# Local attention written out: shift by transposes, 64-row scores, rotation shared with GpSimd

## The chip, the cores and the metric

The kernel runs on one core of a Trainium2 chip. A core has a tensor engine (PE; its weight loads are listed as PEld), VectorE (DVE), ScalarE (ACT), GpSimd (POOL) and a queue engine (SP) that issues DMAs. The engines run their own instruction lists and wait for one another through semaphores. The metric is the device time of one execution in microseconds; a comparison uses the median of several executions.

## The reference

The program is a stack of twelve stages on a tensor x of 4 sequences, 512 tokens and 128 features (2048 tokens, 16 tiles of 128 tokens). Two of the twelve, the fourth and the sixth, are the "local" stage that the change rewrites. Each of them runs this layer twice (WINDOW 64, 8 heads of 64):

```
def _layer(x, wqkv, qs, ksc, wo, lg, lb, w1, b1, w2, b2):
    h = shift_token(x)            # features 64..127 come from the token before
    q, k, v = split(h @ wqkv)     # 128 -> 3 * 512
    q = l2norm(q) * qs; k = l2norm(k) * ksc
    q, k = rotary_xpos(q, k)      # q*cos + rotate_half(q)*sin, scaled
    o = local_attention(q, k, v)  # a token sees itself and up to 64 tokens before it
    x = x + o @ wo
    h = layernorm(shift_token(x)) * lg + lb
    a, g = split(h @ w1 + b1)
    return x + (a * gelu(g)) @ w2 + b2
```

## The kernel before

All of x lies in SBUF as 16 tiles of 128 tokens by 128 features; `y` is the stage's running copy. Per layer there are four parts, one after another, each of them a pipeline over the 16 tiles in which every engine has its own written order.

*Token shift.* `xn` gets features 0 to 63 by a VectorE copy and features 64 to 127 by five DMAs from `y` that move them down one partition (L2312, L2315). This is done twice per layer: ahead of the projection and ahead of the norm of the feed-forward part. TensorE then transposes `xn` (L162) and ScalarE copies the transposes into `xT`.

*Projection and rotation, per tile t.* TensorE projects tile t+3 (L2342, three matmuls of 512 columns). ScalarE squares (L2498), copies q and k (L2500), copies v (L2501) and takes the roots of the sums (L2506). VectorE sums the squares (L2615), clips and inverts (L2621, L2623), scales q and k by the norms (L2626), makes the half-swapped sine product `swp` (L2633, two instructions) and the cosine product `qr` (L2635). TensorE turns the tile: eight 128x128 blocks, each the sum of two matmuls against the identity, one from `qr` and one from `swp` (L2356). ScalarE copies the result into `qT` and `kT` (L2517). ScalarE's order in step t is: square, copies and root for tiles t+2 and t+1, then the wait for the turn of tile t and its two copies. VectorE's order in step t is: sum of squares of tile t+1, then the whole rotation of tile t.

*Attention, per half tile u (four heads).* TensorE turns probabilities (L2396), makes scores (L2379, queries masked to one head so that all 128 rows are used), multiplies by values (L2409, L2413), and once per tile turns the output (L2423) and projects it (L2429). VectorE takes score minus maximum (L2673), copies half of the turned probabilities (L2685), divides (L2691, L2693), adds to `y` (L2700), and masks queries (L2657). ScalarE does the exponentials (L2537) and the other copies. The loop runs once per sequence of four tiles; at the end of each sequence the last tile's output is turned, projected and added before the next sequence starts.

*Feed-forward.* Norm, transposes, two matmuls per step (L2461), gelu (L2576), product (L2747), and the second matmul (L2470), in a loop over two pairs of 512-token groups.

Of the kernel before, what the change touches and what calls it, by code (L numbers as in the profile page):

```python
# [16 lines left out]
ALU = mybir.AluOpType  # L17
# [19 lines left out]
        "values", "gelu_turned", "att_projected", "lf_projected", "lf_values",  # L37
        "lf_out_projected", "lf_scores", "lf_down", "lf_turned", "probs_turned", "scores"],
    "vector": [
        "heads_done", "lf_rotated", "lf_out", "lf_added", "lf_probs_copied_dve",  # L40
        "lf_hidden", "lf_ffn_added", "s4_kernel", "att_added", "maxima", "probs_copied"],
    "scalar": [
        "probs", "lf_kept", "lf_keys", "lf_probs", "lf_probs_copied_act", "lf_out_copied"],
# [2186 lines left out]
HALVES = 2 * TPG  # L2230


def local_layout(k):
# [12 lines left out]
    b["half"] = a.take(2)  # L2246
# [8 lines left out]
    b["hs"] = a.take(TPG, P)  # L2255
# [6 lines left out]
    b["qm"] = a.take(2, HEADSL, P)  # L2262
# [13 lines left out]
def local_sync(k, sp, m, n, ln):  # L2276
# [4 lines left out]
    sp.dma_start(b["half"], k.ins["a0_mask"]).then_inc(once, 16)  # L2281
    sp.dma_start(b["cos"], k.ins["lf_cos"]).then_inc(once, 16)
    sp.dma_start(b["sin"], k.ins["lf_sin"]).then_inc(once, 16)
    low, high = slice(0, DIM // 2), slice(DIM // 2, DIM)
    for layer in range(LAYERS):
# [11 lines left out]
        for part in range(2):  # L2297
            if part:

                sp.wait_ge(k.sem("lf_cleared"), n + 1)  # L2300
                with sp.Fori(0, TILES // 2) as i:
                    for s in range(2):
                        hold(k, sp, "lf_kept", ll * TILES + i * 2 + (s + LEAD))
                        hold(k, sp, "lf_values", 2 * ll * TILES + i * 4 + (2 * s - 2 + LEAD))
                        src = b["v"].rearrange("p t d -> p (t d)")[WINDOW:P, bass.ds(i * (2 * INNER) + s * INNER, INNER)]
                        sp.dma_start(b["early"][0:WINDOW, s, :, 0:HDL],
                                     src.rearrange("p (a h d) -> p a h d", h=2, d=HDL)[:, :, 0, :])\
                            .then_inc(k.sem(f"lf_early{s}"), 16)

            sp.wait_ge(k.sem("lf_y_ready"), 2 * ll + part + 1)  # L2310
            moved = k.sem("lf_shifted")
# [6 lines left out]
def sequences(eng, sequence):  # L2318

    with eng.Fori(0, BATCH - 1) as bt:  # L2320
        sequence(bt, False)
    sequence(BATCH - 1, True)


SHIFTS = 16 * (1 + BATCH)


def local_pe(k, pe, m, n, ln):
    b = local_layout(k)
    for layer in range(LAYERS):  # L2330
        ll = n * LAYERS + layer
        pe.wait_ge(k.sem("lf_halves_joined"), 2 * ll + 1)
        pe.wait_ge(k.sem("lf_shifted"), SHIFTS * (2 * ll + 1))
        transpose_pe(k, pe, k.xn)
        pe.wait_ge(k.sem("xT_ready"), (k.xt_calls[m] + 2 * layer + 1) * GROUPS)
        pe.wait_ge(k.sem("lf_weights"), 32 * (ll + 1))

        def project(tile, t):
            pe.wait_ge(k.sem("lf_staged"), tile + (t + 1))
            pe.wait_ge(k.sem("lf_kept"), tile + (t - 1 + LEAD))  # L2340
            for part in range(3):
                o = pe.matmul(k.ps[:, 3 * (t % 2) + part, :], b["hs"][:, t % TPG, :], b["wqkv"][:, part, :],  # L2342
                              start=True, stop=True)
            o.then_inc(k.sem("lf_projected"), 1)

        def sequence(bt, last):
            tile = ll * TILES + bt * TPG
            for t in range(TPG):
                if t + 3 < TPG or not last:
                    project(tile, t + 3)  # L2350
                pe.wait_ge(k.sem("lf_rotated"), tile + (t + 1 + LEAD))
                pe.wait_ge(k.sem("lf_keys"), tile + (t + LEAD))
                for c in range(2 * PAIRS):

                    for part in ("qr", "swp"):
                        o = pe.matmul(k.ps[:, 6 + c // PAIRS, c % PAIRS * P:(c % PAIRS + 1) * P],  # L2356
                                      b[part][:, t % 2, c * P:(c + 1) * P], k.ident[:, :],
                                      start=(part == "qr"), stop=(part == "swp"))
                o.then_inc(k.sem("lf_turned"), 1)

        for t in range(3):
            project(ll * TILES, t)
        sequences(pe, sequence)

        pe.wait_ge(k.sem("lf_keys"), LEAD + (ll + 1) * TILES)
        pe.wait_ge(k.sem("lf_ffn_weights"), 80 * (ll + 1))

        def scores(bt, u):

            at, tile, t = ll * BATCH * HALVES + bt * HALVES, ll * TILES + bt * TPG, u // 2  # L2370
            if u % 2 == 0:
                pe.wait_ge(k.sem("lf_queries_masked"), tile + (t + 1))
            if u >= 2:
                pe.wait_ge(k.sem("lf_maxima"), at + (u - 1))
            for h in range(4):
                head = 4 * (u % 2) + h

                for to, key, keys in (((0, P, P), (P, P - WINDOW, WINDOW)) if h % 2 == 0 else ((SEEN, P - WINDOW, SEEN),)):
                    o = pe.matmul(k.ps[:, 2 * (u % 2) + h // 2, to:to + keys], b["qm"][:, t % 2, head, :],  # L2379
                                  b["kT"].rearrange("p a c -> p (a c)")  # L2380
                                  [:, bass.ds(bt * SEQ + (head // 2 * (P + TOKENS) + t * P + key), keys)],
                                  start=True, stop=True)
            o.then_inc(k.sem("lf_scores"), 1)

        def sequence(bt, last):
            at, tile = ll * BATCH * HALVES + bt * HALVES, ll * TILES + bt * TPG

            def turn(u):
                pe.wait_ge(k.sem("lf_probs"), at + (u + 1 + LEAD))
                pe.wait_ge(k.sem("lf_probs_copied_act"), at + (u + LEAD))  # L2390
                pe.wait_ge(k.sem("lf_probs_copied_dve"), at + (u + LEAD))
                for pair in range(2):

                    heads = b["p"][:, u % 2, 2 * pair:2 * pair + 2, :].rearrange("p h c -> p (h c)")
                    for c, first in enumerate((P, 0, 2 * SEEN - P)):
                        o = pe.transpose(k.ps[:, 4 + pair, c * P:(c + 1) * P], heads[:, first:first + P], k.ident[:, :])  # L2396
                o.then_inc(k.sem("lf_probs_turned"), 1)

            def values(u):
                t = u // 2  # L2400
                pe.wait_ge(k.sem("lf_probs_copied_act"), at + (u + 1 + LEAD))
                pe.wait_ge(k.sem("lf_probs_copied_dve"), at + (u + 1 + LEAD))
                if u % 2 == 0:
                    pe.wait_ge(k.sem("lf_out"), tile + (t + LEAD))
# [28 lines left out]
            for u in range(HALVES):  # L2433
                turn(u)
                if u + 2 < HALVES or not last:
                    scores(bt, u + 2)
# [515 lines left out]
```

## Time and profile before

| | us |
|---|---|
| runs (three), lowest, median, highest | 4464.82, 4480.43, 4481.71 |
| the profiled execution | 4471.79 |
| its span | 4470.0 |
| busy: TensorE, VectorE, ScalarE, GpSimd | 3399.2, 2306.8, 1518.3, 252.7 |
| first local stage, layer 1: projection and rotation | 1042.4 to 1150.5 |
| the same layer: attention | 1150.5 to 1308.5 |
| second token shift (DMA) | 1308.5 to 1340.5 |
| norm and feed-forward | 1340.5 to 1392.6 |

The clock of the records starts with the span. The two local stages have two layers each, so every part of the table occurs four times. A share of busy time is a mean over all twelve stages; what the change is worth has to be read from these four parts.

### The profile page before, as it was taken

How to read it: one execution, taken by the hardware profiler on the slowest of the kernel's cores; microseconds unless marked ns; L12 is line 12 of the kernel's file. 1: busy time of each engine (PE TensorE's matmuls, PEld its weight loads, DVE VectorE, ACT ScalarE, POOL GpSimd, SP SyncE). 2: the span in 40 equal slices, each digit the busy share in tenths (PEclk: the TensorE clock that was granted, in tenths of full speed). 3: DMA queues.
4: the chain of work that ended last, by engine and by line, in shares of the span. 5: the costliest groups of instructions: out<-in, count | busy, mean ns of one | idle time of the engine just before them, and what ended most of it. 6: DMA issues, size and time to landing. Idle time of an engine off the chain costs nothing. (4 is left out here: it accounts for less than half of the span.)

```text
span 4470.0 us, 63793 instructions
## 1 busy us (share of the span) xinstructions
PE 3399.2 (76%) x20672; PEld 2455.3 (55%) x20672; DVE 2306.8 (52%) x6203; ACT 1518.3 (34%) x3734; POOL 252.7 (6%) x356
## 2 busy tenths in 40 slices
PE   5699999746865995899599388548353928899879
PEld 4577777644863793344378268537332924444434
DVE  1466666315633753576475266433462445556455
ACT  2333333424532552255255145312111212245412
POOL 1100000010000000000000000021202020001100
PEclk8899999878987998799799789878676959989789
DMA  5100000050000000000100000016301714400034
GB/s 159 41 2 4 2 4 0 11 179 7 5 9 22 1 7 6 14 1 1 30 3 7 23 4 6 8 61 200 103 3 64 204 36 93 97 1 1 4 81 110
DMA packets 122499, 180.44 MB, mean 40 GB/s; under 512 B 47304, under 2 KB 93128, under 8 KB 117704
## 3 DMA queue, kind: packets, MB, share of 16 engines
q1 hardware_dynamic: 113832, 160.70, 12.9%
q0 software_dynamic: 7424, 16.86, 1.2%
q8 instruction: 101, 1.65, 0.2%
q14 instruction: 86, 0.70, 0.1%
q10 hardware_dynamic: 1056, 0.52, 0.0%
HBM read 148.86 MB, written 20.53 MB: 38 GB/s over the span
## 5 line engine op out<-in xcount | busy, mean ns | idle before, releaser
L162 PE MATMUL ps<-ident,xn 128*128 128x128 f32 x272 | 68.2, 428 | 472.1 <-DVE xn L143 280.9
L1143 PE MATMUL ps<-arena 32*128 32x512 f32 (+3 forms) x1024 | 328.6, 595 | 10.0 <-DVE arena L1326 5.0
L1157 PE MATMUL ps<-arena 32*128 32x512 f32 (+3 forms) x1024 | 328.3, 581 | 9.8 <-ACT arena L1275 9.6
L162 PEld LDWEIGHTS ps<-ident,xn 128*128 128x128 f32 x272 | 50.1, 219 | 487.4 <-DVE xn L143 295.4
L759 PEld LDWEIGHTS ps<-arena 128*128 128x128 f32 x2048 | 262.3, 192 | 97.1 <-issue 95.9
L1275 ACT ACTIVATE arena<-ps 128x512 f32<-128x512 f32 (+3 forms) x384 | 199.1, 549 | 273.5 <-DVE ps L1362 139.2
L2537 ACT ACTIVATE arena<-arena 128x192 f32<-128x192 f32 x512 | 226.5, 444 | 171.1 <-DVE arena L2673 171.1
L851 ACT ACTIVATE arena<-ps,arena 128x512 f32<-128x512 f32 x256 | 176.0, 688 | 315.1 <-DVE arena L927 313.8
L2356 PEld LDWEIGHTS ps<-ident,arena 128*128 128x128 f32 x2048 | 237.4, 192 | 56.6 <-DVEq L2636 45.4
L2356 PE MATMUL ps<-ident,arena 128*128 128x128 f32 x2048 | 240.6, 276 | 28.1 <-DVEq L2636 23.0
L733 PE MATMUL ps<-arena 128*128 (+1 forms) x512 | 259.6, 594 | 0.0
L1795 PE MATMUL ps<-xT,arena 128*128 128x512 f32 x544 | 256.9, 596 | 1.4 <-ACT arena L242 1.4
L759 PE MATMUL ps<-arena 128*128 (+1 forms) x2048 | 254.2, 269 | 0.1
L2379 PE MATMUL ps<-arena 128*128 (+3 forms) x1536 | 225.7, 299 | 8.7 <-DVE arena L2657 8.7
L939 DVE COPY arena<-ps 128x512 f32<-128x512 f32 x256 | 176.7, 690 | 93.7 <-PE ps L748 91.2
L2673 DVE CUSTOM_DVE_ANT_0 arena<-ps,arena 128x192 f32<-128x192 f32 x512 | 152.7, 354 | 107.8 <-PE ps L2379 99.7
L2379 PEld LDWEIGHTS ps<-arena 128*128 128x128 f32 x1536 | 202.6, 198 | 9.4 <-issue 9.4
L1143 PEld LDWEIGHTS ps<-arena 32*128 32x128 f32 x1024 | 147.1, 198 | 106.2 <-DVE arena L1329 60.6
L927 DVE TENSOR_REDUCE arena<-ps 128x1 f32<-128x512 f32 x256 | 175.8, 687 | 35.5 <-PE ps L733 26.6
L2342 PE MATMUL ps<-arena 128*128 128x512 f32 x384 | 179.9, 609 | 5.0 <-DVE arena L2611 4.9
L1157 PEld LDWEIGHTS ps<-arena 32*128 32x128 f32 x1024 | 139.4, 193 | 79.8 <-ACT arena L1275 45.9
L1888 DVE TENSOR_TENSOR arena<-arena,ps 128x512 f32<-128x512 f32 x136 | 93.5, 687 | 161.4 <-PE ps L1806 96.9
(301 smaller groups left out, 6744.2 us busy)
## 6 DMA issues: line engine op xcount, KB each, us to landing
arena<-in_l_w SPq DMA_DIRECT2D x80, 512.0 KB, 4.5
arena<-gates_dram SPq DMA_DIRECT2D x64, 512.0 KB, 6.5
arena<-in_l_w SPq DMA_DIRECT2D x48, 514.0 KB, 4.6
arena<-slots_in SPq DMA_DIRECT2D x32, 256.0 KB, 3.0
arena<-in_l_w SPq DMA_DIRECT2D x34, 192.0 KB, 2.4
slots_out<-arena SPq DMA_DIRECT2D x20, 260.0 KB, 5.5
arena<-arena SPq DMA_DIRECT2D x68, 64.0 KB, 2.2
slots_in<-arena POOLq DMA_DIRECT2D x16, 256.0 KB, 9.4
```

What stands on the lines that cost most here:

```text
L733: o = pe.matmul(k.ps[:, SCORE_BANKS[step % SLOTS], 0:cols], b["qm"][:, s, j * P:(j + 1) * P], b["k"][:, bass.ds(bt * SEQ, cols)], start=Tr ...
L759: o = pe.matmul(k.ps[:, 4 + s % 2, j * c.width:(j + 1) * c.width], b["pT"][:, step % 2, t * P:(t + 1) * P], b["v"].rearrange("p t d -> p ( ...
L851: a.activation(b["p"][:, step % SLOTS, 0:cols], src, ACT.Exp, bias=b["negmax"][:, step:step + 1], scale=-1.0 if c.bias else 1.0, accum_out ...
L939: v.tensor_copy(b["pT"][:, step % 2, 0:cols], k.ps[:, 2 + step % 2, 0:cols])\
L1143: pe.matmul(k.ps[:, MAX_BANKS[mm % len(MAX_BANKS)], 0:cols], b["q"][group(j), g, bt * SEQ + t * P:bt * SEQ + (t + 1) * P], b["k"][group(j) ...
L1157: o = pe.matmul(k.ps[:, bank, first:SEQ], b["k"][group(j), g, bt * SEQ + t * P:bt * SEQ + (t + 1) * P], b["q2"][group(j), it % 2, first:SE ...
L1275: a.activation(to[:, first:SEQ], k.ps[:, bank, first:SEQ], ACT.Exp).then_inc(k.sem("fa_exp"), 1)
L1795: o = pe.matmul(k.ps[:, 4 + 2 * (step % 2) + half, :], weights(step)[:, half * P:(half + 1) * P], k.xT[:, g * GROUP:(g + 1) * GROUP], star ...
L2342: o = pe.matmul(k.ps[:, 3 * (t % 2) + part, :], b["hs"][:, t % TPG, :], b["wqkv"][:, part, :], start=True, stop=True)
L2356: o = pe.matmul(k.ps[:, 6 + c // PAIRS, c % PAIRS * P:(c % PAIRS + 1) * P], b[part][:, t % 2, c * P:(c + 1) * P], k.ident[:, :], start=(pa ...
L2379: o = pe.matmul(k.ps[:, 2 * (u % 2) + h // 2, to:to + keys], b["qm"][:, t % 2, head, :], b["kT"].rearrange("p a c -> p (a c)") [:, bass.ds ...
L2537: o = a.activation(b["p"][:, u % 2, h, :], b["s"][:, u % 2, h, :], ACT.Exp, scale=-1.0, bias=b["negmax"][:, u % 2, h:h + 1], accum_out=b[" ...
```

## The change

The loops over sequences become straight code over 16 tiles, with constants in the waits. Beyond that:

- The token shift uses no DMA. Ahead of the projection TensorE transposes `y` itself; ScalarE copies the lower 64 rows, VectorE copies the upper 64 rows one column further right. Ahead of the norm TensorE multiplies the upper 64 features by a shift matrix and a carry matrix (four matmuls), ScalarE copies the result into `xn` and GpSimd copies the lower 64 features.
- The cosine product moves to GpSimd, which waits for the scaled q and k. VectorE adds the sine product to the keys (`join_keys`), one tile late, and only this releases the turn on TensorE. The turn is eight matmuls (queries) and four plain transposes (keys).
- Scores use 64 rows: the two heads of a pair lie in the lower and upper half of the array and write to different PSUM banks. The masking of queries goes.
- The early-values copy moves from VectorE to GpSimd.

The loop of ScalarE, GpSimd's cosine product, VectorE's join and order, the DMAs that go, the shift on TensorE and the scores:

```
+        for t in range(TILES):
+            if t + 2 < TILES:
+                keep(t + 2)
+            if t + 1 < TILES:
+                lengths(t + 1)
+            a.wait_ge(k.sem("lf_turned"), tile + t + 1)
...
+def local_pool(k, po, m, n, ln):
...
+            po.wait_ge(k.sem("lf_scaled"), tile + t + 1)
+            if t >= 2:
+                po.wait_ge(k.sem("lf_turned"), tile + t - 1)
+            po.tensor_tensor(turned, qk, b["tc"][:, t % TPG, :, :].unsqueeze(2).broadcast_to([P, 2, HEADSL, HDL]), ALU.mult)\
+                .then_inc(k.sem("lf_cosines"), 1)
...
-            v.tensor_tensor(turned, qk, b["tc"][:, t, :, :].unsqueeze(2).broadcast_to([P, 2, HEADSL, HDL]), ALU.mult)
-            v.drain()
-            v.sem_inc(k.sem("lf_rotated"), 1)
+        def join_keys(t):
+            v.wait_ge(k.sem("lf_cosines"), tile + t + 1)
+            keys = b["qr"][:, t % 2, INNER:2 * INNER]
+            v.tensor_tensor(keys, keys, b["swp"][:, t % 2, INNER:2 * INNER], ALU.add).then_inc(k.sem("lf_rotated"), 1)
+        add_squares(0)
+        for t in range(TILES):
+            if t + 1 < TILES:
+                add_squares(t + 1)
+            rotate(t)
+            if t:
+                join_keys(t - 1)
+        join_keys(TILES - 1)
...
-            sp.dma_start(k.xn[1:P, :, high], b["y"][0:P - 1, :, high]).then_inc(moved, 16)
-            for bt in range(BATCH):
-                t = bt * TPG
-                sp.dma_start(k.xn[0:1, t + 1:t + TPG, high], b["y"][P - 1:P, t:t + TPG - 1, high]).then_inc(moved, 16)
...
+            pe.matmul(k.ps[:, i, :], b["move"][:, 0, :], b["y"][:, 2 * i * TPG:2 * (i + 1) * TPG, HALF:DIM], start=True, stop=False)
+            pe.matmul(own[:, :, 1:TPG, :], b["move"][:, 1, :], y[:, 2 * i:2 * i + 2, 0:TPG - 1, HALF:DIM], start=False, stop=True)\
+                .then_inc(k.sem("lf_shifted"), 1)
...
+            for pair in range(2):
+                score(pair, 0, 0, P, P)
+                o = score(pair, 1, 0, P - WINDOW, SEEN)
+                score(pair, 0, P, P - WINDOW, WINDOW).then_inc(k.sem("lf_scores"), 1)
+            o.then_inc(k.sem("lf_scores"), 1)
```

How VectorE's list of one tile stands in the projection part, before. L2615 is the sum of squares of the next tile, L2633 the sine product, L2635 the cosine product, behind which the turn is released:

```order
L2615 TENSOR_REDUCE arena<-arena 128x16 [waits lf_squares]
L2610 REGISTER_ALU
L2611 ISA [waits lf_projected]
L2611 COPY arena<-xT 128x128
L2621 TENSOR_SCALAR arena<-arena 128x16 [waits lf_lengths]
L2623 RECIPROCAL arena<-arena 128x16
L2626 TENSOR_TENSOR arena<-arena 128x1024
L2633 TENSOR_TENSOR arena<-arena 128x16x32 [waits lf_turned]
L2633 TENSOR_TENSOR arena<-arena 128x16x32
L2635 TENSOR_TENSOR arena<-arena 128x1024
```

The same engine and place now. L2625 is the sum of squares of the next tile, L2643 the sine product, L2650 the join of the keys of the tile before:

```order
L2625 TENSOR_REDUCE arena<-arena 128x16 [waits lf_squares]
L2631 TENSOR_SCALAR arena<-arena 128x16 [waits lf_lengths]
L2633 RECIPROCAL arena<-arena 128x16
L2636 TENSOR_TENSOR arena<-arena 128x1024
L2643 TENSOR_TENSOR arena<-arena 128x16x32 [waits lf_turned]
L2643 TENSOR_TENSOR arena<-arena 128x16x32
L2650 TENSOR_TENSOR arena<-arena 128x512 [waits lf_cosines]
```

The copy and the cosine product of 1024 elements are gone; an addition of 512 elements stands at the end, and it belongs to the tile before the one that was just rotated.

TensorE's scores of one half tile in the attention part, before (L2379, all with 128 rows):

```order
L2379 ISA [waits lf_maxima]
L2379 MATMUL ps<-arena 128x128
L2379 ISA
L2379 MATMUL ps<-arena 128x64
L2379 MATMUL ps<-arena 128x192
L2379 ISA
L2379 MATMUL ps<-arena 128x128
L2379 ISA
L2379 MATMUL ps<-arena 128x64
L2379 MATMUL ps<-arena 128x192
```

And now (L2363; the 192 columns use the upper 64 rows of the array, the 128 and the 64 columns the lower):

```order
L2363 MATMUL ps<-arena 128x128 [waits lf_maxima]
L2363 MATMUL ps<-arena 128x192
L2363 MATMUL ps<-arena 128x64
L2363 MATMUL ps<-arena 128x128
L2363 MATMUL ps<-arena 128x192
L2363 MATMUL ps<-arena 128x64
```

The columns are the same; the register instructions are gone, and within a pair the 192 columns stand between the 128 and the 64.

## Rows read from the trace of the kernel before

**Rows 1.** Busy time by part: projection and rotation, attention, feed-forward loop (us, busy, clock).
```profile
1042.40:1150.50 108.10, 99.86 (x608) 75.52 (x608) 86.53 (x126) 56.42 (x97) 0.00 (x0) 1.00 0.00 1
1150.50:1308.50 158.00, 143.85 (x1152) 139.23 (x1152) 90.35 (x384) 83.87 (x306) 0.00 (x0) 0.96 0.03 6
1353.60:1392.60 39.00, 34.80 (x144) 20.15 (x144) 11.59 (x16) 9.43 (x14) 0.00 (x0) 0.94 0.00 0
```

**Rows 2.** Timeline around the token shifts: start, duration, engine, line, idle before and releaser.
```profile
1005.47 0.27 DVE L2585 MEMSET xn<- 1x256 f32 x1
...
1046.28 1.22 DVE L2615 TENSOR_REDUCE arena<-arena 128x16 f32<-128x1024 f32 x1 [3.76 <-ACT arena L2498]
...
1340.47 3.19 DVE L130 BATCH_NORM_STATS2 stats<-xn 128x6 f32<-128x128 f32 x16 [31.18 <-DMA xn<-arena]
...
1399.27 0.69 DVE L2600 TENSOR_TENSOR arena<-arena 128x512 f32<-128x512 f32 x1 [5.38 <-DMA arena<-in_lf_scales]
...
1436.21 9.23 PE L2342 MATMUL ps<-arena 128*128 128x512 f32 x16 [1.22 <-DVE arena L2611]
...
1441.97 1.22 DVE L2615 TENSOR_REDUCE arena<-arena 128x16 f32<-128x1024 f32 x1 [5.61 <-ACT arena L2498]
```

**Rows 3.** Timeline of projection and rotation, two tiles of the steady stretch.
```profile
1097.96 3.73 PE L2356 MATMUL ps<-ident,arena 128*128 128x128 f32 x32
...
1101.83 1.09 ACT L2517 ACTIVATE arena<-ps 128x512 f32 x2 [2.65 <-PE ps L2356]
...
1102.80 1.03 ACT L2498 ACTIVATE arena<-ps 128x1024 f32<-128x1024 f32 x1
...
1103.86 1.22 DVE L2615 TENSOR_REDUCE arena<-arena 128x16 f32<-128x1024 f32 x1 [0.27 <-ACT arena L2498]
...
1105.36 0.17 DVE L2621 TENSOR_SCALAR arena<-arena 128x16 f32<-128x16 f32 x1
...
1107.32 1.30 DVE L2633 TENSOR_TENSOR arena<-arena 128x512 f32<-128x512 f32 x2 [0.15 <-issue]
...
1110.26 3.73 PE L2356 MATMUL ps<-ident,arena 128*128 128x128 f32 x32
```

**Rows 4.** Busy time (first number: TensorE) and granted clock around a short gap of TensorE.
```profile
1154.90:1156.70 1.80, 0.00 (x0) 0.00 (x0) 1.20 (x8) 1.80 (x9) 0.00 (x0) 0.98 0.00 0
1156.70:1160.00 3.30, 3.20 (x14) 3.23 (x15) 0.56 (x1) 2.11 (x9) 0.00 (x0) 0.50 0.02 5
```

**Rows 5.** Groups of GpSimd's instructions, the one that reads and writes SBUF.
```profile
L1097 POOL TENSOR_SCALAR_AFFINE_SELECT arena<-arena 128x128 f32<-128x128 f32 x128 | 37.4, 292 | 279.9 <-ACT arena L1269 279.9
```

**Rows 6.** Timeline: a GpSimd instruction, and one VectorE line beside it and later.
```profile
1787.88 6.92 POOL L1089 MEMSET arena<- 128x8192 f32 x1 [796.18 <-DVEq L2762]
...
1792.47 2.37 DVE L137 TENSOR_SCALAR ln_a<-moments 128x16 f32<-128x16 f32 x1
...
1804.53 0.17 DVE L137 TENSOR_SCALAR ln_a<-moments 128x16 f32<-128x16 f32 x1
```

**Rows 7.** Timeline of TensorE in the attention, values of one even half to the next.
```profile
1207.02 0.39 PE L2409 MATMUL ps<-arena 128*128 128x128 f32 x2
...
1209.25 0.82 PE L2396 MATMUL ps<-ident,arena 128*128 128x128 f32 x6
1209.91 1.71 PE L2379 MATMUL ps<-arena 128*128 x12
...
1215.41 0.48 PE L2409 MATMUL ps<-arena 128*128 128x128 f32 x2
```

**Rows 8.** Timeline of TensorE: output projection of the same tile in two neighbouring sequences.
```profile
1178.43 1.11 PE L2429 MATMUL ps<-arena 128*128 128x128 f32 x8
...
1216.79 1.11 PE L2429 MATMUL ps<-arena 128*128 128x128 f32 x8
```

**Rows 9.** Timeline in another stage: the first and last of four 32-row matmuls.
```profile
1908.91 0.69 PE L1143 MATMUL ps<-arena 32*128 32x512 f32 x1
...
1908.93 0.69 PE L1157 MATMUL ps<-arena 32*128 32x512 f32 x1
```

More of the change, by code:

```diff
@@ L2343, in project @@
                               start=True, stop=True)
             o.then_inc(k.sem("lf_projected"), 1)
[L2346 to L2359, printed above, removed]
@@ new lines, in turn @@
+        def turn(t):
+            pe.wait_ge(k.sem("lf_rotated"), tile + t + 1)
+            if t:
+                pe.wait_ge(k.sem("lf_keys"), tile + t)
+            for c in range(PAIRS):
+                for part in ("qr", "swp"):
+                    pe.matmul(k.ps[:, 6, c * P:(c + 1) * P], b[part][:, t % 2, c * P:(c + 1) * P], k.ident[:, :],
+                              start=(part == "qr"), stop=(part == "swp"))
+            for c in range(PAIRS):
+                o = pe.transpose(k.ps[:, 7, c * P:(c + 1) * P], b["qr"][:, t % 2, (PAIRS + c) * P:(PAIRS + c + 1) * P],
+                                 k.ident[:, :])
+            o.then_inc(k.sem("lf_turned"), 1)
@@ new lines, in local_pe @@
+        scores(0)
+        scores(1)
+        for u in range(2 * TILES):
+            turn_probs(u)
+            if u + 2 < 2 * TILES:
+                scores(u + 2)
+            if u % 2 == 0 and u:
+                turn_out(u // 2 - 1)
+            values(u)
+            if u % 2 == 0 and u:
+                project_out(u // 2 - 1)
+        turn_out(TILES - 1)
+        project_out(TILES - 1)
+        y = b["y"].rearrange("p (s t) d -> p s t d", t=TPG)
+        pe.wait_ge(k.sem("lf_tables"), 64 * (n + 1))
@@ new lines, in local_pe, with up @@
+        pe.wait_ge(k.sem("xT_ready"), (calls + 2) * GROUPS)
+        at = ll * GROUPS * CH
+        def up(step):
+            g, c = divmod(step, CH)
+            if step >= 2:
+                pe.wait_ge(k.sem("lf_hidden"), at + step - 1)
+            for half in range(2):
+                o = pe.matmul(k.ps[:, 2 * (step % 2) + half, :], b["w1"][:, half, c, :], k.xT[:, g * GROUP:(g + 1) * GROUP],
+                              start=True, stop=True)
+            o.then_inc(k.sem("lf_up"), 1)
@@ new lines, in down @@
+        def down(g):
+            pe.wait_ge(k.sem("lf_hidden"), at + CH * (g + 1))
+            for j in range(TPG):
+                for c in range(CH):
+                    o = pe.matmul(k.ps[:, 4 + g, j * P:(j + 1) * P], b["hid"][:, g % 2, c, j * P:(j + 1) * P], b["w2"][:, c, :],
+                                  start=(c == 0), stop=(c == CH - 1))
+            o.then_inc(k.sem("lf_down"), 1)
+        for step in range(GROUPS * CH):
+            up(step)
+            if step % CH == 1 and step > CH:
+                down(step // CH - 1)
@@ L2728, in local_dve @@
+        maxima(0)
+        maxima(1)
+        for u in range(2 * TILES):
+            copy(u)
+            if u + 2 < 2 * TILES:
+                maxima(u + 2)
+            if u % 2:
+                if u > 1:
+                    add(u // 2 - 1)
+                out(u // 2)
+        add(TILES - 1)
         v.wait_ge(k.sem("lf_ffn_weights"), 80 * (ll + 1))
-        v.wait_ge(k.sem("lf_shifted"), SHIFTS * (2 * ll + 2))
+        v.wait_ge(k.sem("lf_low"), ll + 1)
+        v.wait_ge(k.sem("lf_moved"), 2 * (ll + 1))
```

548 lines of the change are left out of this document (239 added, 309 removed).

## The prediction

> **What bounds the kernel now.** I read the busy shares by part first, then the timeline of one steady tile in each part, then the waits at the part borders. The reader is to see that the four parts have four different limits.
>
> Projection and rotation takes 108.1 us and TensorE is busy for 99.9 of them at full clock [rows 1]. In the timeline [rows 3] the turn of one tile starts at 1097.96, ScalarE copies it at 1101.83, squares tile t+3 at 1102.80, VectorE sums these squares at 1103.86 the moment they are there, starts the rotation at 1105.36, and the turn that follows two tiles later starts at 1110.26. So there is a closed cycle, turn, copy, square, sum, rotation, turn: 3.87 + 0.97 + 1.06 + 1.50 + 3.26 (the sine products end at 1108.62) + 1.64 (cosine product and hand-over) = 12.30 us. It carries two tiles, 6.15 us each. Sixteen tiles are 14 x 6.15 = 86 us and 22 us to fill and drain.
>
> The attention takes 158.0 us with TensorE busy for 143.9 [rows 1]. From the values of one even half to those of the next it is 8.39 us [rows 7], a chain without a gap: values, output projection, turn, scores (from 1209.91), maxima, exponentials, copy, values. Four such tiles are 33.6 us, but the same tile of the next sequence comes 38.36 us later [rows 8], so a sequence's end costs 4.8 us.
>
> At the two shifts everything stands: 31.18 us of VectorE's wait ahead of the norm, for the DMAs into xn [rows 2]. Ahead of the projection, y is complete at 1005.47 and the first sum of squares starts at 1046.28; in layer 2 VectorE has its scales at 1399.27 and the first sum comes at 1441.97 [rows 2].
>
> **The shifts: what goes.** After the change nothing at these borders waits for a DMA but the weights. Layer 1, first shift: clearing and the first shifted copy are an estimated 3 us, a projection on a cold TensorE to its first sum takes 5.76 us (1436.21 to 1441.97 [rows 2]); so the sum starts at 1014.2 instead of 1046.28, 32 us earlier. Layer 2: the weights still land at 1399.27, then 5.76 us, 1405.0 instead of 1441.97: 37 us. Before the norm: four matmuls of up to 512 columns (at half clock eight records, 4.6 us by the 9.23 us of sixteen [rows 2]) and one more copy of 0.7 us, about 5.3 us instead of 31.2: 26 us. Sum: 2 x (32 + 37) + 4 x 26 = 242 us. With every border 2 us off either way this is 226 to 258.
>
> **The attention.** Two 64-row matmuls side by side are not in this stage's trace, but another stage starts four 32-row matmuls of 512 columns within 0.02 us [rows 9], so row groups do run together. Scores now take 1.55 us (to the values that follow); started in order, the 192 columns beside 128 and 64, I take 1.0. Only one of a tile's two scores lies on the chain, so 0.5 us a tile, 8 us a layer (0 if they don't overlap, 12 if they do fully). Three of four sequence ends go: 3 x 4.8 = 14 us. That is 22 us a layer, 88 in all (56 to 104). GpSimd's early copy has a tile's time to be done, so it costs nothing.
>
> **The feed-forward loop.** TensorE idles 4.2 of 39.0 us [rows 1], mostly at the end of each of the two rounds; one end goes and the second matmul of one group stands behind steps of the next. I take 3.5 us a layer, 14 in all (0 to 17).
>
> So 242 + 88 + 14 = 344 us go.
>
> **Projection and rotation: what comes.** By its instructions this part gets lighter: the turn has 8 matmuls of two records and 4 transposes of one instead of 32 records, VectorE loses 1024 elements and adds 512. But the order closes the cycle over one tile. ScalarE's list is unchanged: it squares tile t+1 only after it has copied the turn of tile t-2. Before, this turn waited for the rotation of t-2, and VectorE then had the whole of t-1 to do meanwhile. Now it waits for the join of t-2, which is the last thing VectorE does in the step of t-1; the next thing on VectorE is the sum of tile t+1. So nothing is left to do beside it: VectorE, ScalarE and TensorE run in turn, and GpSimd's share is hidden in an engine that would be idle. One tile now costs the whole cycle: turn 3.87 x 20/32 = 2.4, hand-overs 0.1, copy 0.97, square 1.06, wait to the rotation 1.50 (here ScalarE's two copies and the root, which stay as in [rows 3]), rotation to the end of the sine products 3.26, join of 512 elements 0.8 (half of the sine pair's 1.30 and a drain). Sum 10.1 us instead of 6.15.
>
> Two things are added to that. TensorE then works 5 of 10 us, and stands still for about 5 us ahead of each turn. In [rows 4] 1.8 us of standing still is followed by 3.3 us at a granted clock of 0.50, the 1.2 GHz level, in dense work. A turn that starts so does 1.65 of its 2.5 us of full-speed work in the first 3.3 us: 4.15 us, 1.65 more (0 if the clock stays up, 2.5 if all is slow). And the cosine product on GpSimd is released by the scaled q and k, that is just ahead of VectorE's sine products and join. In [rows 6] a VectorE instruction that takes 0.17 us took 2.37 and ended at 1794.84, when GpSimd's 6.92 us instruction ended (1794.80): a VectorE instruction can be held until GpSimd's is through. GpSimd's price for 128x1024 with two inputs is not in the trace: below, the fill of [rows 6] at 0.85 ns an element gives 0.87 us; above, eight times the 128x128 select, 8 x 0.292 = 2.34 us [rows 5]. I take 2.0, near the select, since that one also reads SBUF and this product reads two operands. I put the whole of it on VectorE's way (0 if VectorE goes first throughout).
>
> The Trainium skill (SBUF — State Buffer, Who interferes with whom) says that a VectorE instruction with two SBUF inputs and a GpSimd instruction that reads SBUF exclude each other for the whole instruction, whichever starts first. By that rule the sine products or the join lose GpSimd's full time; the trace agrees for a one-input instruction beside a fill, and no row shows it for two inputs. Its page GPSIMD Engine Reference (Performance versus the Vector engine) gives 4497 ns for a two-input add of 2048 elements, an estimate of 2.25 us here, by which the sum below would be 14 us longer.
>
> So a tile costs 10.1 + 1.65 + 2.0 = 13.8 us. Fill and drain keep their 22 us and take two held rotations and one slow turn more, 28. The part becomes 28 + 14 x 13.8 = 221 instead of 108: +113 us a layer, 452 in all. Each microsecond on the cycle is worth 56 us.
>
> **Sum.** 452 - 344 = +108 us. The profiled execution took 4471.8 (span 4470.0 and 1.8 around it), within the runs' 4464.8 to 4481.7 and 9 below their median. 4471.8 + 108 = 4580 us. With the bounds of the gains (282 to 379) and 1.0 to 2.3 us for the hold, its own range is 4490 to 4660.
>
> **Rivals.**
> 1. GpSimd is the one that waits and VectorE is never held: 11.8 us a tile, 24 + 165 = 189, +81 a layer, 325 - 344 = -19, 4453 us. For it: VectorE's instructions follow one another within 0.15 us [rows 3] and GpSimd has to be woken by a semaphore. Against it: [rows 6]. 18%.
> 2. No hold and the clock stays up: 10.1 us, 22 + 141 = 163, +55 a layer, 221 - 344 = -123, 4349 us. Against it: [rows 4]. 8%.
> 3. The cycle doesn't close, because a square gets ahead: then VectorE bounds at 1.50 + 3.26 + 0.8 = 5.6 us, 22 + 78 = 100, -8 a layer, 4471.8 - 344 - 32 = 4096 us. The written orders speak against it. 5%.
> 4. GpSimd needs 3 us or more and the whole turn is slow: 10.1 + 2.5 + 3.0 = 15.6, 28 + 218 = 246, +138 a layer, 552 - 344 = +208, 4680 us. It decides from a GpSimd time of 2.5 us. 14%.
>
> **Chances.** My forecast has 55%. What this kernel's measurement can tell from no change is about 0.5%, 22 us. Faster by more: rivals 2 and 3, half of rival 1 (-19 with its own width), and 7% from the forecast's lower tail, 0.29. Within it: the rest of rival 1 and 5% of the forecast, 0.14. Slower: 0.57. The range leaves out rival 3, part of rival 2 and the upper part of rival 4: 4390 to 4690.
>
> **What would show it.** In the changed profile the turns in the projection part should stand 13 to 15 us apart and the part take about 220 us; VectorE's sum of squares should wait for ScalarE's square in every tile, 5 us or more. 10 us apart with turns of 2.5 us means rival 2; 5.6 us apart means that I read the cycle wrongly. A sine product or join of 2 us or more shows the hold, a clock of 0.50 at each turn the rest. The waits for xn must be gone (about 5 us ahead of the norm), and the attention should take about 136 us with no step at the sequence ends. The forecast is wrong if GpSimd's product is short or harmless, or if the shifts still stand for more than 15 us.

## The result, and the profile after

The changed kernel takes 4602.84 us (median; 4598.25 to 4605.35), the kernel before 4474.15 beside it. The ratio is 1.0281, with a 95% interval of 1.0261 to 1.0301. The forecast was 4580 us.

The two profiled executions, 4471.79 and 4605.35 us, are compared stretch by stretch. Each stretch runs between two VectorE instructions: the first sum of squares, the first maximum of the attention, the last addition to `y`, the norm. The four numbers are the two layers of the first and of the second local stage.

| stretch | before | after | all four layers | forecast |
|---|---|---|---|---|
| projection and rotation: first sum to first maximum | 107.2 each | 218.9, 219.7, 222.4, 220.2 | +452.4 | +452 |
| shift of layer 1: norm of the stage to first sum | 50.7, 52.3 | 18.4, 18.4 | -66.1 | -64 |
| feed-forward and shift of layer 2: norm to first sum | 101.5, 99.3 | 60.5, 61.1 | -79.2 | -81 |
| ahead of the norm: last addition to norm | 32.3 to 32.4 | 6.5, 4.5, 4.5, 4.5 | -109.3 | -104 |
| attention: first maximum to last addition | 154.7, 154.0, 154.0, 153.2 | 136.8, 134.1, 134.1, 134.1 | -76.8 | -88 |
| feed-forward of layer 2: norm to the next stage's norm | 52.5, 52.6 | 50.9, 50.9 | -3.2 | -7 |
| sum | | | +117.8 | +108 |

The other 16 us of the difference of 133.6 lie outside the local stages, whose code alone was changed. Ahead of the first local stage 5 us are added (it starts at 1000.7 instead of 995.6); in the profiles of the experiments below it starts between 991 and 1001, so that is spread between executions. Behind the second local stage 12 us are added (1540.8 us to the end instead of 1528.7). That is not shown to be spread: in the profiles of all eleven experiments the same stretch takes 1533.6 to 1544.0 us, and there is only one profile of the kernel before. Some 9 of the 12 us lie in two stretches of 247 us, which now take 251 at a granted clock of 0.73 instead of 0.76. Why is open, and it was not part of the forecast.

Busy time by part in the kernel after, layer 1 of the first local stage: projection and rotation, attention, feed-forward loop (columns as in [rows 1]; the fifth pair is GpSimd):

```profile
1015.25:1236.80 221.55, 106.30 (x415) 76.81 (x413) 113.75 (x115) 56.45 (x97) 38.76 (x18) 0.74 0.00 1
1236.80:1374.85 138.05, 132.01 (x1152) 121.06 (x1152) 71.83 (x336) 84.31 (x306) 8.87 (x28) 0.95 0.04 8
...
1392.00:1430.00 38.00, 34.78 (x152) 20.78 (x151) 12.64 (x19) 10.53 (x16) 0.00 (x0) 0.94 0.00 0
```

Beside [rows 1], TensorE's busy time in the first part rose from 99.9 to 106.3 us though it has fewer records (415 for 608), since its granted clock fell from 1.00 to 0.74. VectorE is busy for half of the 221.55 us. No engine is the bound: they take turns. The groups of the page (busy, mean ns | idle before, releaser) show where they wait and what got slower:

```profile
L2339 PE MATMUL ps<-ident,arena 128*128 128x128 f32 x1024 | 224.5, 408 | 455.4 <-DVE arena L2650 450.4
...
L2625 DVE TENSOR_REDUCE arena<-arena 128x16 f32<-128x1024 f32 x64 | 78.1, 1220 | 348.2 <-ACT arena L2489 347.9
...
L2643 DVE TENSOR_TENSOR arena<-arena 128x512 f32<-128x512 f32 x128 | 223.0, 1780 | 5.9
```

The sine products (L2643) take 1780 ns on average, 128 of them, where the two of a tile took 1.30 us together before [rows 3], and the sum of squares waits 348 us in 60 waits, 5.8 each, for ScalarE's square. The timeline of one full step answers to [rows 3]:

```profile
1078.12 0.69 DVE L2650 TENSOR_TENSOR arena<-arena 128x512 f32<-128x512 f32 x1
...
1078.87 3.70 PE L2339 MATMUL ps<-ident,arena 128*128 128x128 f32 x16 [7.19 <-DVE arena L2650]
...
1083.04 1.09 ACT L2510 ACTIVATE arena<-ps 128x512 f32<-128x512 f32 x2 [10.40 <-PE ps L2342]
...
1084.02 1.03 ACT L2489 ACTIVATE arena<-ps 128x1024 f32<-128x1024 f32 x1
...
1085.08 1.22 DVE L2625 TENSOR_REDUCE arena<-arena 128x16 f32<-128x1024 f32 x1 [6.26 <-ACT arena L2489]
...
1086.58 0.17 DVE L2631 TENSOR_SCALAR arena<-arena 128x16 f32<-128x16 f32 x1 [0.28 <-ACT arena L2498]
...
1088.46 2.34 POOL L2575 TENSOR_TENSOR arena<-arena 128x1024 f32<-128x1024 f32 x1 [11.57 <-DVE arena L2636]
1088.48 3.48 DVE L2643 TENSOR_TENSOR arena<-arena 128x512 f32<-128x512 f32 x2
1092.03 0.69 DVE L2650 TENSOR_TENSOR arena<-arena 128x512 f32<-128x512 f32 x1
```

Read it as a ring: join, turn (L2339), ScalarE's copy (L2510) and square (L2489), sum (L2625), rotation from 1086.58, sine products until 1091.96, next join. One tile costs one round, 13.9 us here and 13.65 to 14.4 in the full steps of this layer, 13.85 on average. Busy time and granted clock of the turn up to its copy, and of the projection behind it:

```profile
1078.87:1083.04 4.17, 4.17 (x21) 4.17 (x22) 0.00 (x0) 0.00 (x0) 0.00 (x0) 0.58 0.00 0
1083.04:1085.60 2.56, 2.54 (x6) 0.76 (x4) 0.52 (x1) 2.56 (x4) 0.00 (x0) 1.00 0.00 0
```

After 7.19 us without work the turn runs at 0.58 on average: at 0.50, the level of 1.2 GHz, until 1081.50, and at 1.00, that of 2.4 GHz, from 1082.50 on. The projection behind it runs at 1.00. The first turns of this layer take 4.67 us at 0.50; from the tile at 1161.30 on they have settled at 3.93 us (0.62), and the round at 13.65. VectorE's timeline at the shifts answers to [rows 2]:

```profile
1019.13 1.22 DVE L2625 TENSOR_REDUCE arena<-arena 128x16 f32<-128x1024 f32 x1 [2.54 <-ACT arena L2489]
...
1381.36 3.19 DVE L128 BATCH_NORM_STATS2 stats<-xn 128x6 f32<-128x128 f32 x16 [6.22 <-ACT xn L2550]
...
1435.26 0.69 DVE L2616 TENSOR_TENSOR arena<-arena 128x512 f32<-128x512 f32 x1 [2.77 <-DMA arena<-in_lf_scales]
...
1441.86 1.22 DVE L2625 TENSOR_REDUCE arena<-arena 128x16 f32<-128x1024 f32 x1 [5.24 <-ACT arena L2489]
```

The wait ahead of the norm is 6.22 us instead of 31.18, and ends with ScalarE's copy, not with a DMA. In layer 2 the only DMA that VectorE still waits for there is that of the weights (1435.26). TensorE's timeline in the attention, values of one even half (L2395) to the next, answers to [rows 7]; L2363 are the scores:

```profile
1302.00 0.49 PE L2395 MATMUL ps<-arena 128*128 128x128 f32 x2
...
1305.08 1.10 PE L2363 MATMUL ps<-arena 64*128 64x128 f32 x12
1306.11 0.49 PE L2395 MATMUL ps<-arena 128*128 128x128 f32 x2
...
1309.85 0.49 PE L2395 MATMUL ps<-arena 128*128 128x128 f32 x2
```

That is 7.85 us instead of 8.39, and the scores take 1.03 us to what follows. Across a sequence's end the additions to `y` (L2691) now go on at the same pace, 7.86 us apart.

### The profile page after: what moved, and what is told of

It is laid out like the page before. It is cut to its first block, busy times and chain, and to the rows that moved or that the text cites. A ratio compares the mean times of both kernels' runs of the same rounds, so it can differ in the third digit from the quotient of the medians.

```text
span 4603.6 us, 59708 instructions
## 1 busy us (share of the span) xinstructions
PE 3412.3 (74%) x19936; PEld 2404.7 (52%) x19936; DVE 2339.5 (51%) x5955; ACT 1524.7 (33%) x3742; POOL 444.6 (10%) x544
## 4 chain that ended last, share of the span: by engine, by line
PE 66%; DVE 14%; ACT 6%; DMA 4%; POOL 4%; issue 4%; DVEq 2%; SPq 0%; ACTq 0%; POOLq 0%
PE ps L1793 5%; PE ps L2339 5%; PE ps L731 5%; PE ps L757 5%; PE ps L1141 4%; DVE arena L2643 4%; PE ps L2363 3%; PE ps L1155 3%; PE ps L1169 3%; PE ps L1804 3%; PE ps L746 2%; PE ps L1536 2%; PE ps L2399 2%; PE ps L2450 2%; DMA arena<-in_l_w 2%
## 5 line engine op out<-in xcount | busy, mean ns | idle before, releaser
L2339 PE MATMUL ps<-ident,arena 128*128 128x128 f32 x1024 | 224.5, 408 | 455.4 <-DVE arena L2650 450.4
L2339 PEld LDWEIGHTS ps<-ident,arena 128*128 128x128 f32 x1024 | 210.1, 314 | 501.9 <-DVE arena L2650 495.3
L757 PEld LDWEIGHTS ps<-arena 128*128 128x128 f32 x2048 | 262.1, 191 | 97.3 <-issue 96.1
L2510 ACT ACTIVATE arena<-ps 128x512 f32<-128x512 f32 x128 | 69.5, 594 | 652.8 <-PE ps L2342 652.8
L2575 POOL TENSOR_TENSOR arena<-arena 128x1024 f32<-128x1024 f32 x64 | 150.2, 2347 | 1204.8 <-DVE arena L2636 1204.8
L2625 DVE TENSOR_REDUCE arena<-arena 128x16 f32<-128x1024 f32 x64 | 78.1, 1220 | 348.2 <-ACT arena L2489 347.9
L2643 DVE TENSOR_TENSOR arena<-arena 128x512 f32<-128x512 f32 x128 | 223.0, 1780 | 5.9
L2329 PE MATMUL ps<-arena,xT 128*128 128x512 f32 x384 | 188.8, 635 | 13.1 <-DMA arena<-in_lf_scales 8.2
```

Of the source, the lines that this page charges most:

```text
L757: o = pe.matmul(k.ps[:, 4 + s % 2, j * c.width:(j + 1) * c.width], b["pT"][:, step % 2, t * P:(t + 1) * P], b["v"].rearrange("p t d -> p ( ...
L2329: o = pe.matmul(k.ps[:, 3 * (t % 2) + part, :], k.xT[:, t * P:(t + 1) * P], b["wqkv"][:, part, :], start=True, stop=True)
L2339: pe.matmul(k.ps[:, 6, c * P:(c + 1) * P], b[part][:, t % 2, c * P:(c + 1) * P], k.ident[:, :], start=(part == "qr"), stop=(part == "swp"))
L2643: v.tensor_tensor(swapped[:, :, :, own], qk[:, :, :, other], b["ts"][:, t % TPG, :, own].unsqueeze(2).broadcast_to([P, 2, HEADSL, 32]), AL ...
```

## The experiments

All start from the changed kernel. "After" below is its profile shown above; times are medians, ratios are to the kernel before on the same chip. Three theories were to be told apart: the order closes a ring over one tile; GpSimd's product holds VectorE; the cold clock lengthens the turn. The rival to the first is that the order is innocent and the other two make up the whole loss.

### The join in its own step

```
             rotate(t)
-            if t:
-                join_keys(t - 1)
-        join_keys(TILES - 1)
+            join_keys(t)
```

> VectorE joins the keys of tile t in the step of tile t instead of one step later; nothing else changes. Theory (the order closes the cycle over one tile): the turn of a tile is now released before the sum and the rotation of the next, so VectorE is the bound: sum 1.14, rotation with the held sine products 5.4, join 0.74, a little wait for the root, 7.3 to 7.6 us a tile instead of 13.9. The projection and rotation part becomes 28 + 14 x 7.45 = 132 us instead of 221, the whole 4605 - 4 x 89 = 4248 us (4230 to 4290). The hold of the sine products (3.48 us for the pair) stays. Rival (the order is innocent, the part is long because of GpSimd's product and the slow turns): turns stay 13 to 14 us apart and the time stays at 4600.

Measured: 4203.25 us, ratio 0.9378 (0.9358 to 0.9398). One moved line takes 0.0903 of the time before, some 400 us, off the changed kernel and makes it faster than the one before. Its timeline from one join to the next:

```profile
1067.08 0.69 DVE L2650 TENSOR_TENSOR arena<-arena 128x512 f32<-128x512 f32 x1
...
1067.83 2.05 PE L2339 MATMUL ps<-ident,arena 128*128 128x128 f32 x16 [0.47 <-DVE arena L2650]
...
1070.35 1.08 ACT L2510 ACTIVATE arena<-ps 128x512 f32<-128x512 f32 x2 [2.03 <-PE ps L2342]
...
1070.69 2.35 POOL L2575 TENSOR_TENSOR arena<-arena 128x1024 f32<-128x1024 f32 x1 [4.83 <-DVE arena L2636]
1070.70 3.49 DVE L2643 TENSOR_TENSOR arena<-arena 128x512 f32<-128x512 f32 x2
...
1074.27 0.69 DVE L2650 TENSOR_TENSOR arena<-arena 128x512 f32<-128x512 f32 x1
```

It is 7.19 us, in which VectorE works without a gap. The hold is there as before (3.49), and a turn takes 2.5 us to its copy (1067.83 to 1070.35), so the clock's term went with the stand-still. Projection and rotation takes 124 us. The order is not innocent: it is the larger part of the loss. The time lies below the 4230 to 4290 us expected: the 132 us for the part carried rounds of 7.45 us and too much for fill and drain.

### ScalarE's squares first

```
+        keep(2)
         for t in range(TILES):
-            if t + 2 < TILES:
-                keep(t + 2)
             if t + 1 < TILES:
                 lengths(t + 1)
+            if t + 3 < TILES:
+                keep(t + 3)
             a.wait_ge(k.sem("lf_turned"), tile + t + 1)
```

> Only ScalarE's order changes: in step t it takes the root of tile t+1, then squares and copies tile t+3, then waits for the turn of tile t; VectorE's join stays one tile late. Theory (the cycle turn, copy, square, sum, rotation, join is what costs): the squares now lie two tiles ahead of the turn, VectorE does not wait for them, 7.2 to 8.5 us a tile (7.2 is VectorE's own work in the run with the early join; up to 1.3 more if the late turn holds the sine products), the whole 4200 to 4285 us, 4230 as one number. Rival (it is the late join itself, not the cycle through the square, that costs): 13.7 us a tile and 4600 us as before this edit.

Measured: 4493.24 us, ratio 1.0024 (1.0009 to 1.0040). Both expectations missed. Its timeline, again from join to join:

```profile
1080.82 0.69 DVE L2651 TENSOR_TENSOR arena<-arena 128x512 f32<-128x512 f32 x1
1081.43 1.21 DVE L2626 TENSOR_REDUCE arena<-arena 128x16 f32<-128x1024 f32 x1
...
1085.72 1.08 ACT L2511 ACTIVATE arena<-ps 128x512 f32<-128x512 f32 x2 [6.11 <-PE ps L2342]
...
1086.69 0.22 ACT L2498 ACTIVATE arena<-arena 128x16 f32<-128x16 f32 x1
...
1086.94 0.17 DVE L2632 TENSOR_SCALAR arena<-arena 128x16 f32<-128x16 f32 x1 [4.30 <-ACT arena L2498]
...
1092.39 0.69 DVE L2651 TENSOR_TENSOR arena<-arena 128x512 f32<-128x512 f32 x1
```

The sum of squares (1081.43) no longer waits. But ScalarE's root L2498 (1086.69) still stands behind the copy of the turn, and VectorE waits 4.30 us for it at 1086.94. So the ring closed again, through the root instead of the square: 11.57 us, shorter only by the square and the sum. I had named one link as if it were the ring. What closes it is that ScalarE waits for a turn that the late join has only just released, while VectorE waits for whatever stands behind it.

### ScalarE's copy of the turn one step later

```
             if t + 1 < TILES:
                 lengths(t + 1)
-            a.wait_ge(k.sem("lf_turned"), tile + t + 1)
-            ...
+            if t:
+                turned(t - 1)
+        turned(TILES - 1)
```

> VectorE's late join stays, ScalarE's order changes only so far that in step t it copies the turn of tile t-1 behind the root of tile t+1 (before: the turn of tile t). Theory (the cycle closes over one tile because something that VectorE needs for the next rotation, square or root, stands behind the copy of a turn that the late join has only just released): now neither stands there, so VectorE bounds with 7.2 us a tile, at most 8.5 if the late turn holds the sine products; the whole 4200 to 4285 us, 4215 as one number. Rival (the late join costs by itself, whatever ScalarE does): 11.5 us a tile or more, 4490 us.

Measured: 4253.42 us, ratio 0.9496 (0.9478 to 0.9513). The late join alone costs little, 53 us against the run with the early join (0.9496 less 0.9378); with nothing that VectorE needs behind the copy, the rounds of the first layer take 7.2 to 8.9 us, 7.8 on average. In the one of this timeline, 7.70, the sum waits for nothing and the clipping (1070.62) 0.29 us for the root:

```profile
1068.38 0.69 DVE L2655 TENSOR_TENSOR arena<-arena 128x512 f32<-128x512 f32 x1
...
1070.62 0.17 DVE L2636 TENSOR_SCALAR arena<-arena 128x16 f32<-128x16 f32 x1 [0.29 <-ACT arena L2498]
...
1076.08 0.69 DVE L2655 TENSOR_TENSOR arena<-arena 128x512 f32<-128x512 f32 x1
```

Late join and ScalarE's order make the ring together; moving either far enough opens it.

### TensorE kept at work

```
+            for _ in range(8):
+                pe.matmul(k.ps[:, 6, :], k.ident[:, :], b["wqkv"][:, 0, :], start=True, stop=True)
             pe.wait_ge(k.sem("lf_rotated"), tile + t + 1)
```

The wait for ScalarE's copies of the turn before stands ahead of the eight.

> Before each turn TensorE makes eight matmuls of 512 columns (an estimated 6.9 us at full clock, against 7.17 of standing still) whose result is overwritten by the turn; everything else stays. Theory (the turn takes 4.17 us to its copy because the granted clock is 0.5 after the stand-still): the clock stays at 1.00, the turn takes 2.5 us to the copy, the cycle 12.25 us instead of 13.9, and the whole is 4 x 15 x 1.65 = 99 us shorter, 4506 us (4490 to 4540). Rival (the turn is slow by itself: weight loads or PSUM): the clock is 1.00 but the turn still takes 4.2 us, time 4600 or more.

Measured: 4534.44 us, ratio 1.0111 (1.0088 to 1.0135). Busy time and clock of one turn, from its first record to its copy:

```profile
1088.82:1091.34 2.52, 2.52 (x21) 2.52 (x22) 0.00 (x0) 0.00 (x0) 0.00 (x0) 1.00 0.00 0
```

The same 21 records take 2.52 us at 1.00 instead of 4.17 at 0.58, and steady rounds are 12.25 us, as expected: the clock it was. The gain, 1.0281 less 1.0111 or 76 us, falls short of 99 because the filler itself is late at the end: the last turn, whose tile VectorE had long joined, waits for ScalarE's copy of the turn before it and then for the whole filler. Timeline of the last:

```profile
1201.06 7.13 PE L2337 MATMUL ps<-arena,ident 128*128 128x512 f32 x16 [1.18 <-ACT arena L2512]
...
1208.03 1.95 PE L2341 MATMUL ps<-ident,arena 128*128 128x128 f32 x16
```

The last join ends at 1197.35 and the last turn starts at 1208.03, 10.7 us later; in the changed kernel that takes 5.4 us. If the other three layers are like this one, that is 21 us in all.

### Half the cosine product, and all of it on VectorE

The first kernel leaves GpSimd the queries and gives VectorE the keys; the second gives VectorE both. The late join stays in both.

```
-            po.tensor_tensor(turned, qk, b["tc"]..., ALU.mult)
+            po.tensor_tensor(turned[:, 0, :, :], qk[:, 0, :, :], b["tc"]..., ALU.mult)
```

> GpSimd makes the cosine product of the queries only (512 elements); VectorE makes that of the keys behind its sine products. Theory (a sine product is held for as long as GpSimd's product runs): GpSimd's product takes 1.2 us, the sine pair 1.30 + 1.1 = 2.4 us instead of 3.48, the keys' product adds 0.7, so the cycle is 13.5 us and the whole 4605 - 4 x 15 x 0.4 = 4581 us (4570 to 4600). Rival (the sine products are slow for another reason, their operands or their place in the order): the pair stays at 3.5 us, the cycle becomes 14.6, the time 4647.

> The cosine product goes from GpSimd to VectorE, behind the sine products; order and late join stay, so the cycle over one tile stays. Theory (GpSimd's product holds the sine products for its whole time): the sine pair takes 1.30 us instead of 3.48, the product adds 1.22 us, so the cycle is 0.96 us shorter, 12.8 instead of 13.75, and the whole 4603 - 4 x 15 x 0.96 = 4545 us (4530 to 4560). Rival (the sine products are slow by themselves and GpSimd's work was free): the cycle is 1.2 us longer, 4675 us.

Measured: half, 4582.60 us, ratio 1.0229 (1.0209 to 1.0250); all, 4544.68 us, ratio 1.0147 (1.0132 to 1.0163). GpSimd's product and the sine pair in the timeline of the first:

```profile
1081.68 1.26 POOL L2575 TENSOR_TENSOR arena<-arena 128x512 f32<-128x512 f32 x1 [12.38 <-DVE arena L2637]
1081.69 2.40 DVE L2644 TENSOR_TENSOR arena<-arena 128x512 f32<-128x512 f32 x2
```

The sine pair in the timeline of the second:

```profile
1074.87 1.29 DVE L2638 TENSOR_TENSOR arena<-arena 128x512 f32<-128x512 f32 x2
```

Busy time and clock of one of its turns, up to the copy:

```profile
1078.13:1082.81 4.68, 4.67 (x21) 4.68 (x22) 0.00 (x0) 0.00 (x0) 0.00 (x0) 0.50 0.00 0
```

The pair takes 3.48, 2.40 and 1.29 us beside a GpSimd product of 2.34, 1.26 and none: it loses 2.19, 1.11 and 0, GpSimd's time less 0.15. That is a hold, and it scales. The totals came as expected, but in part by luck, since TensorE's turn got longer in both. In the first a settled round takes 13.65 us as in the changed kernel and not 13.5, because the settled turn takes 4.40 us at 0.55 instead of 3.93 at 0.62; projection and rotation gives 11 us over the four layers, of the 23 by the ratios. In the second the turn is slow throughout (4.68 us at 0.50), and a settled round takes 13.37 us from sum to sum, not 12.8. The part takes 209 us instead of 219 to 222, 46 of the 60 us (1.0281 less 1.0147). What lies outside the part in either run is not explained; in the profile of the second 8 us of it are ahead of the first local stage, where the kernels are the same.

### Scores of one row group after the other

```
             for pair in range(2):
                 score(pair, 0, 0, P, P)
-                o = score(pair, 1, 0, P - WINDOW, SEEN)
                 score(pair, 0, P, P - WINDOW, WINDOW).then_inc(k.sem("lf_scores"), 1)
+            for pair in range(2):
+                o = score(pair, 1, 0, P - WINDOW, SEEN)
```

> The six score matmuls of a half tile are issued with the four of the lower row group first and the two of the upper group last; number, shapes and results stay. Theory (the scores are shorter because the two row groups run beside each other): they now run mostly one after the other, 1.4 to 1.5 us to the values instead of 1.03, a tile of the attention takes 8.3 instead of 7.86 us, the whole 4605 + 4 x 16 x 0.42 = 4632 us. Rival (the gain came from the register instructions that went): 1.03 us and 4605 us stay.

Measured: 4630.96 us, ratio 1.0333 (1.0314 to 1.0353), 23 us above the changed kernel by the ratios. TensorE's timeline, scores to scores two half tiles later:

```profile
1308.18 1.42 PE L2363 MATMUL ps<-arena 64*128 64x128 f32 x12
1309.52 0.49 PE L2396 MATMUL ps<-arena 128*128 128x128 f32 x2
...
1316.48 1.41 PE L2363 MATMUL ps<-arena 64*128 64x128 f32 x12
```

The same six matmuls take 1.34 us to the next instead of 1.03, and a tile 8.30 us. In this profile, of the slowest of the four executions (4644.26 us), the attention takes 49 us more over four layers than in the changed kernel, not 23: 0.45 us in each of thirteen full tiles a layer are 23 of them, and in the first layer the rest lies at its start, where it takes 29.6 us at a granted clock of 0.65 from the first scores to the first addition instead of 23.3 at 0.78. So 0.3 us of the score's gain of 0.52 is the two row groups side by side, which here took interleaving them in the order; the rest, from 1.55 to 1.34, is not separated here.

### The second shift by DMA again

```
+        sp.dma_start(k.xn[1:P, :, HALF:DIM], b["y"][0:P - 1, :, HALF:DIM]).then_inc(k.sem("lf_moved"), 16)
+        for t in range(0, TILES, TPG):
+            sp.dma_start(k.xn[0:1, t + 1:t + TPG, HALF:DIM], b["y"][P - 1:P, t:t + TPG - 1, HALF:DIM])...
```

TensorE's shift matmuls and ScalarE's copies of them go.

> Of the changed kernel only the second shift of each layer, ahead of the norm, is put back to five DMAs from y into xn. Theory (each such wait was 26 to 28 us longer with DMAs, and nothing hides it): 4 x 27 = 108 us more, 4603 + 108 = 4711 us (4700 to 4720), the wait ahead of the norm 31 us. Rival (the DMAs are quicker with GpSimd and VectorE idle, or hidden): 4603 to 4650 us.

Measured: 4702.53 us, ratio 1.0481 (1.0458 to 1.0503), 89 us above the changed kernel by the ratios and 100 by the medians. The norm in VectorE's timeline:

```profile
1403.87 3.19 DVE L128 BATCH_NORM_STATS2 stats<-xn 128x6 f32<-128x128 f32 x16 [32.05 <-DMA xn<-arena]
```

The four waits are 31.9 to 32.1 us again, 26 to 28 more than with the shift on TensorE. The gain of this shift is the DMA's wait.

### Both repairs, and the balance of the turn

Join in its own step and cosine product on VectorE, as in the run with all of it there (both); with VectorE joining half of the keys (half); with no join, TensorE adding all sine parts (none).

```
             rotate(t)
+            join_keys(t)                       # both
-            keys = b["qr"][:, t % 2, INNER:2 * INNER]
+            keys = b["qr"][:, t % 2, INNER + 2 * P:2 * INNER]   # half
```

> The join in the tile's own step and the cosine product on VectorE, both. By the run with the early join VectorE takes 7.18 us a tile, 2.18 of it the hold; without the hold and with 1.22 for the product it is 6.22 us, TensorE needs 5.1. The whole is 4203 - 4 x 15 x 0.96 = 4146 us (4130 to 4165), 7 to 7.5% below before. Rival (with less work on each tile another engine or a wait takes over at about 7 us): 4190 to 4203 us.

> As the run with both, but VectorE joins only the last two of the four key blocks; TensorE adds the sine part of the first two by matmuls, as it did for all blocks before. VectorE 6.22 - 0.27 = 5.95 us a tile, TensorE 2.32 x 26/20 + 2.74 = 5.76. The whole 4146 - 60 x 0.27 = 4130 us (4115 to 4150). Rival: TensorE now bounds with waits in between, 6.2 to 6.5 us a tile, 4146 to 4165 us.

> As the run with half a join, but VectorE joins nothing and TensorE adds all sine parts by matmuls, as before the change. VectorE 5.87 - 0.34 = 5.5 us a tile, TensorE 2.32 x 32/20 + 2.74 = 6.45, so TensorE bounds: 6.2 to 6.5 us a tile against 5.87, the whole 4121 + 60 x 0.45 = 4148 us (4135 to 4160). Rival (the half join is no better balanced): 4110 to 4125 us.

Measured: both 4140.84 us, ratio 0.9249 (0.9236 to 0.9263); half 4121.15 us, 0.9207 (0.9186 to 0.9227); none 4130.97 us, 0.9211 (0.9195 to 0.9228). All three beat the kernel before and the changed one; half and none can't be told apart by the ratios. "None" missed both its expectations (4135 to 4160, the rival 4110 to 4125). By the profiles projection and rotation takes 427 us over four layers with both, 410 with half and 426 with none. Two joins in the timeline of "half":

```profile
1065.52 0.43 DVE L2648 TENSOR_TENSOR arena<-arena 128x256 f32<-128x256 f32 x1
...
1071.39 0.42 DVE L2648 TENSOR_TENSOR arena<-arena 128x256 f32<-128x256 f32 x1
```

Busy time over 35 us of the same stretch:

```profile
1060.00:1095.00 35.00, 31.86 (x186) 22.71 (x186) 33.01 (x49) 20.76 (x37) 0.00 (x0) 1.00 0.00 1
```

Rounds of 5.87 us, VectorE busy for 33.0 of 35 us and TensorE for 31.9, clock 1.00: here an engine is the bound again, and two are nearly level. In "none" the rounds are 6.15 us. By the totals, moving the product back to VectorE is worth about the same whether the ring is open or closed: 0.9378 to 0.9249 here, 1.0281 to 1.0147 there, 58 and 60 us. In the part itself it is 69 us here and 46 there, where the slower turn takes some of it back.

## Why the prediction was right

**The ring.** It forecast 13.8 us a tile from 10.1 + 1.65 + 2.0; the tile above has 13.9, the mean 13.85: turn to copy 4.17 (forecast 2.4 + 0.1 + 1.65 = 4.15), copy 0.98 (0.97), square 1.06 (1.06), sum to rotation 1.50 (1.50), rotation to the end of the sine products 5.38 (3.26 + 2.0), to the join and from there to the turn 0.82 (0.8). The part was forecast at 221 us and took 219 to 222. The turn's 4.17 us is this tile's, between 4.67 early in the layer and 3.93 later, so that its agreement to 0.02 us is luck; the other terms repeat. The run with the early join shows that the ring is the cause and not a coincidence of sums.

**One step of its argument was too narrow.** It derived the ring from the square alone. The run with the squares first shows a second link, the root; both were in the list that I quoted ("square, copies and root ... then the wait for the turn"). The forecast did not suffer, because both closed the ring at once.

**The terms do not simply add.** The prediction priced clock and hold as additions to the ring. With the ring open the clock's term is nothing (2.5 us a turn in the run with the early join), and the hold's stays.

**The hold.** Taken at 2.0, between 0.87 and 2.34; it was 2.19, with GpSimd at 2.34, which is eight times the select of [rows 5]. The row that the forecast leaned on, [rows 6], was another case: the GpSimd instruction there is a fill, which reads nothing, and VectorE's has one input. Rival 1 (VectorE never held) is refuted by the pair's 3.48 and by the two doses; rival 4 needed 2.5 us. The Trainium skill (SBUF — State Buffer, Who interferes with whom) says that a VectorE instruction with two SBUF inputs and a GpSimd instruction that reads SBUF exclude each other; the trace agrees, 3.48 us beside the product and 1.29 without it.

**The clock.** Rival 2 needed full-speed turns; the turn runs at 0.58 here, and 1.65 us of it go when TensorE is kept at work, as forecast (1.41 of a settled turn).

**The gains.** 334.6 us instead of 344. The shifts gave 2 + 5 us more than forecast (the norms' wait shrank by 27.3 on average, not 26). The price there was read wrongly and came near by luck: the 9.23 us of [rows 2], taken as half clock, ran at a granted clock of 0.80, and the wait forecast at 5.3 us was 6.22 once and 4.22 three times. The term that was mis-sized is the attention's, 76.8 for 88: I took one sequence's end from [rows 8], a step of 38.36 us, but the three steps of that layer average 37.7 (additions at 1174.56 and 1287.65, three sequences apart, in the trace of before), so an end cost 4.1, not 4.8. Over twelve ends that is 8 of the 11 us. The feed-forward of layer 2, where it stands alone in the table, gave 1.6 a layer, not 3.5; why was not looked into. The measured 4602.84 us lie 23 above the forecast: 10 are these gains and 16 lie outside the local stages, less the 2.5 by which the profiled execution is slower than the median.

## What to carry to other kernels

When an edit moves the release of one engine (here the turn, now behind a join) later in another engine's list, write down for each engine what stands behind the wait, and follow the ring once around: count how many tiles it carries. If it carries one, its engines run in turn and each of them idles; here moving one instruction by one step was worth some 400 us, and making the turn or the sine products shorter 76 and 60. Work that is moved to an idle engine has to be priced by what it holds on the busy one.

## What the runs showed of the hardware that was not expected

- The hold left no overlap worth having: VectorE lost 2.19 of GpSimd's 2.34 us and 1.11 of 1.26.
- Who started first changed nothing for VectorE's pair. In the run with the late copy six of the first layer's sixteen products took 2.78 to 2.79 us instead of 2.34, and the pair of sine products beside them no longer than elsewhere. The timeline of one of them:

```profile
1064.85 3.45 DVE L2648 TENSOR_TENSOR arena<-arena 128x512 f32<-128x512 f32 x2 [0.78 <-PE ps L2342]
1064.96 2.79 POOL L2580 TENSOR_TENSOR arena<-arena 128x1024 f32<-128x1024 f32 x1 [5.64 <-PE ps L2342]
```

Both were released by the same turn, VectorE started first, and it was GpSimd that lost 0.45 us; the pair took 3.45 us all the same.

- The turn did not warm up in the same way after different stand-stills: after 7.19 us at rest it took 4.17 us, at a granted clock of 0.58 over the whole turn; in the run with the whole cosine product on VectorE, after 5.95 us, it stayed at 0.50 for 4.68 us; and in the changed kernel itself it took 4.67 us at 0.50 after 6.71 us at rest (at 1050.33) and 3.93 at 0.62 after 7.18 (at 1174.96). No run here says why.
